# Weighting routed results by tile and adding them to the output rows with accumulating indirect transfers

### Which function is being tuned?

```python
probs = jax.nn.softmax(xt @ Wg, axis=-1)              # 8 experts
topv, topi = jax.lax.top_k(probs, 2)
topv = topv / jnp.sum(topv, axis=-1, keepdims=True)
cw = jnp.zeros((T, E), x.dtype).at[jnp.arange(T)[:, None], topi].set(topv)
h = gelu(jnp.einsum('td,edf->tef', xt, Wu))            # 256 -> 512
y = jnp.einsum('tef,efd->ted', h, Wd)                  # 512 -> 256
moe = jnp.einsum('ted,te->td', y, cw)
shared = gelu(xt @ W1) @ W2
x = x + jnp.tanh(g_ffn[0]) * (shared + moe)            # xt is layernorm(x)
```

### What was edited?

The scattered rows become 260 wide: beside the 256 features each carries its two experts, the difference of their two logits and its token number. The second block runs all 26 shared tiles first and writes every tile of `X` to the output; the 72 routed tiles follow. For each routed tile a weight for each row is computed with a tanh, applied when the result leaves PSUM, and an indirect transfer issued by GpSimd adds the 128 rows to the output rows in HBM. An add is issued only when the one before it has landed. The load ring has 8 buffers and is freed by the adds; `answers`, the gathers and the mixing are gone. The output gets 128 spare rows for padding. The core of the diff:

```diff
+DW = D + 4
+I1, I2, GP, TK = D, D + 1, D + 2, D + 3
...
+    by_expert = nc.dram_tensor("rows_by_expert", [E * CAP + P, DW], F32).ap()
...
+                        wait(dve, scat[r.slot(4)], r.per(4, 32))
+                        vec.tensor_tensor(extra(r, GP, GP + 1), m8[:, 1:2], m8[:, 0:1], ALU.subtract
...
+                        vec.tensor_copy(extra(r, TK, TK + 1).bitcast(I32), const("token")[:, bass.ds(r.at(1), 1)])
...
-        NS = 4
-        E0, E1 = NS, NS + NJ
-        RING = 5
-        NP = T - ND + NJ
+        E0 = T - ND
+        NP = E0 + NJ
+        RX, RY = 8, 4
         with ExitStack() as c2:
             s2 = lambda name, shape, dt=F32: sb(name, shape, dt, c2)
-            xg = s2("xg", [P, 4, D])
+            xg = s2("xg", [P, RX, DW])
             xgs = s2("xgs", [P, 2, 2, KC, P], F16)
             g = s2("g", [P, 2, F])
             hs = s2("hs", [P, 2, 2, FC, P], F16)
-            yb = s2("yb", [P, 4, D])
-            Y12 = s2("Y12", [P, RING, 2, D])
-            zero = s2("zero", [P, D])
+            yb = s2("yb", [P, RY, D])
+            zero = s2("zero", [P, DW])
...
-            CF = E1 + 1
-
-            PACE = ((0,), (1,), (2,), (3, 4))
-            LOOPS = ((9, 69), (E1 + 4, E1 + 20))
-            LATE = LOOPS[1][0] - CF + (LOOPS[1][1] - LOOPS[1][0]) // UNROLL * RING
-            STEPS = (-4, LOOPS[1][1] + (T - LATE + 1) // 2)
-
-            def sums(s):
-
-                k = 2 * (s - LOOPS[1][1]) + LATE
-                return [Idx(m) for m in ([s - CF] if s < LOOPS[1][1] else [k, k + 1]) if 0 <= m < T]
-
-            def steps2(eng, step, between=lambda: None):
+            LOOPS = ((2, 18), (E0 + 5, E0 + 61))
+            STEPS = (-4, NP + 1)
...
+                def put(t):
+
+                    sp.dma_start(out_d[bass.ds(t.at(P), P), :],
+                                 X[:, bass.ds(t.at(1), 1), :].rearrange("p o d -> p (o d)")).then_inc(written, 16)
+                for t in range(ND):
+                    put(Idx(t))
...
-                        wait(sp, xgt, j.at(1, -3))
-                        r = sp.value_load(ints[0:1, bass.ds(j.at(1), 1)], min_val=0, max_val=E * CAP - P)
-                        sp.dma_start(xg[:, j.slot(4), :], by_expert[bass.ds(r, P), :]).then_inc(xg_in[j.slot(4)], 16)
+                        wait(sp, added, j.at(16, 16 * (1 - RX)))
+                        r = sp.value_load(ints[0:1, bass.ds(j.at(1), 1)], min_val=0, max_val=E * CAP)
+                        sp.dma_start(xg[:, j.slot(RX), :], by_expert[bass.ds(r, P), :]).then_inc(xg_in[j.slot(RX)], 16)
                     p, kind = at(DNS)
-                    if kind == "routed":
-                        j = routed(p)
-                        sp.wait_ge(y_out, j.at(1, 1))
-                        sp.dma_start(answers[bass.ds(j.at(P), P), :], yb[:, j.slot(4), :]
-                                     ).then_inc(stored[j.slot(4)], 16)
-                    for m in ms:
-                        sp.wait_ge(mixed, m.at(1, 1))
-                        sp.dma_start(out_v[bass.ds(m.at(1), 1)].rearrange("o p d -> p (o d)"),
-                                     X[:, bass.ds(m.at(1), 1), :].rearrange("p o d -> p (o d)")
-                                     ).then_inc(written, 16)
+                    if kind == "shared":
+                        sp.wait_ge(s_out, p.at(1, 1))
+                        put(token_tile(p))
...
-                pool.wait_ge(posk_done, 1)
-                for k in range(4):
-                    pool.wait_ge(stored[k], NJ // 4 * 16)
-
-                def place(m):
-
-                    wait(pool, mixed, m.at(1, 1 - RING))
-                    wait(pool, posg_done, m.at(1))
-                    nc.gpsimd.tensor_copy(posg[:, m.slot(RING), :],
-                                          posk[:, bass.ds(m.at(1), 1), :].rearrange("p o d -> p (o d)")
-                                          ).then_inc(posg_done, 1)
-
-                def gather(m):
-                    for a in range(2):
-                        pool.indirect_dma_start(Y12[:, m.slot(RING), a, :], None, answers[:, :],
-                                                bass.IndirectOffsetOnAxis(ap=posg[:, m.slot(RING), a:a + 1], axis=0)
-                                                ).then_inc(y12[m.slot(RING)], 16)
-                for k in range(RING):
-                    place(Idx(k))
-                    if k:
-                        gather(Idx(k - 1))
-                with pool.Fori(0, T // RING - 1) as i:
-                    for k in range(RING):
-                        place(Idx(RING + k, i, RING))
-                        gather(Idx(RING + k - 1, i, RING))
-                for k in range(T // RING * RING, T):
-                    place(Idx(k))
-                    gather(Idx(k - 1))
-                pool.wait_ge(posg_done, T)
-                gather(Idx(T - 1))
+                pool.wait_ge(written, T * 16)
+
+                for j in range(NJ):
+                    pool.wait_ge(y_out, j + 1)
+                    wait(pool, added, 16 * j)
+                    pool.indirect_dma_start(
+                        out_d[:, :], bass.IndirectOffsetOnAxis(ap=xg[:, j % RX, TK:TK + 1].bitcast(I32), axis=0),
+                        yb[:, j % RY, :], None, compute_op=ALU.add).then_inc(added, 16)
...
+                        act.wait_ge(lean_done, j.at(1, 1))
+                        wait(act, share_done, j.at(1, -1))
+                        nc.scalar.activation(lean[:, k:k + 1], lean[:, k:k + 1], ACT.Tanh, scale=-1.0 / WS
+                                             ).then_inc(tanhed, 1)
...
-                        wait(act, stored[j.slot(4)], j.per(4, 16))
-                        nc.scalar.activation(yb[:, j.slot(4), :], yD[p.slot(2)][:, :], ACT.Copy).then_inc(y_out, 1)
+                        act.wait_ge(share_done, j.at(1, 1))
+                        wait(act, added, j.at(16, 16 * (1 - RY)))
+                        nc.scalar.activation(yb[:, j.slot(RY), :], yD[p.slot(2)][:, :], ACT.Copy,
+                                             scale=share[:, j.slot(2):j.slot(2) + 1]).then_inc(y_out, 1)
...
+                        vec.tensor_scalar(first[:, k:k + 1], xg[:, j.slot(RX), I1:I1 + 1],
+                                          of_tile[:, bass.ds(j.at(1), 1)], -0.5, ALU.is_equal, ALU.add
+                                          ).then_inc(first_done, 1)
...
+                        vec.tensor_tensor(lean[:, k:k + 1], first[:, k:k + 1], xg[:, j.slot(RX), GP:GP + 1],
+                                          ALU.mult).then_inc(lean_done, 1)
...
+                        vec.tensor_scalar(share[:, k:k + 1], lean[:, k:k + 1], 1.0, half_gain[:, :], ALU.add, ALU.mult
+                                          ).then_inc(share_done, 1)
...
-    out = nc.dram_tensor("out", (B, L, D), F32, kind="ExternalOutput").ap()
+    out = nc.dram_tensor("out", (T * P + P, D), F32, kind="ExternalOutput").ap()
```

More of the change, by code:

```diff
@@ L101, in tables @@
            np.tile(e8, (P, 1)), np.tile(e8 * CAP, (P, 1)), np.arange(P)[:, None],
-           np.eye(P)[:, :2]]
+           np.eye(P)[:, :2], np.arange(P)[:, None] + P * np.arange(T + 1), np.tile(np.arange(NJ), (P, 1))]
     c16 = [np.eye(P), before, np.ones((P, P))]
@@ L105, in tables @@
             np.ascontiguousarray(np.concatenate(c16, 1).astype(np.float16)))
-C32 = dict(cos=CPB * 2 * D, sin=CPB * 2 * D, smask=D, tri=P, ident=P, e8=E, ebase=E, part=1, pick=2)
+C32 = dict(cos=CPB * 2 * D, sin=CPB * 2 * D, smask=D, tri=P, ident=P, e8=E, ebase=E, part=1, pick=2, token=T + 1, count=NJ)
 C16 = dict(ident=P, before=P, ones=P)
@@ L127, in build @@
     ctx_v = ctx_d.rearrange("b (c p) d -> (b c) p d", p=P)
-    out_v = out_d.rearrange("b (c p) d -> (b c) p d", p=P)
-    by_expert = nc.dram_tensor("rows_by_expert", [E * CAP, D], F32).ap()
-    answers = nc.dram_tensor("answers", [NJ * P, D], F32).ap()
+    by_expert = nc.dram_tensor("rows_by_expert", [E * CAP + P, DW], F32).ap()
     with ExitStack() as ctx:
@@ L154, in build @@
         gains = sb("gains", [P, 2])
-        IDX = sb("IDX", [P, T, 2])
-        POS = sb("POS", [P, T, 2])
-        GAP = sb("GAP", [P, T])
         seen = sb("seen", [P, 2, E], F16)
@@ L192, in build @@
             VS = s1("VS", [P, 2, D], F16)
-            xn2 = s1("xn2", [P, 4, D])
+            xn2 = s1("xn2", [P, 4, DW])
             st6 = s1("st6", [P, 2, 6])
@@ L203, in build @@
             i8 = s1("i8", [P, E], U32)
-            ix = s1("ix", [P, 4, 2])
             one1 = s1("one1", [P, E])
-            gap1 = s1("gap1", [P, 4])
             hot = s1("hot", [P, E], F16)
@@ L577, in step @@
                         wait(act, scat[t.slot(4)], t.per(4, 32))
-                        nc.scalar.activation(xn2[:, t.slot(4), :], X[:, bass.ds(t.at(1), 1), :].rearrange("p o d -> p (o d)"),
+                        nc.scalar.activation(xn2[:, t.slot(4), 0:D], X[:, bass.ds(t.at(1), 1), :].rearrange("p o d -> p (o d)"),
```

(206 more changed lines are left out.)

1 line of the change is left out of this document (removed).

### Where does the old version spend its time?

How to read it: one execution, slowest core, us unless ns; L and a number is a source line. 1 busy time by engine, 2 the same in 40 slices (tenths; PEclk the granted TensorE clock), 3 DMA queues, 4 the chain that set the end, 5 groups by cost and what they waited for, 6 DMA issues and landing times. The chain is left out here.

```text
span 782.7 us, 22382 instructions
## 1 busy us (share of the span) xinstructions
PE 630.4 (81%) x7045; PEld 490.9 (63%) x7046; DVE 508.2 (65%) x1542; ACT 445.6 (57%) x898; POOL 430.6 (55%) x394
## 2 busy tenths in 40 slices
PE   2677887777878777886791999999999999979760
PEld 2456665656656655664580877777777777768650
DVE  6578999999999999999583433333333334246663
ACT  4667877767767777676541455555555555434320
POOL 3378899999999999999873000000000000068885
PEclk9799999999999999999695899999999999989985
DMA  6111121221122122211111222222222222134444
GB/s 238 44 56 54 56 72 53 83 80 60 60 80 80 45 77 80 67 36 54 43 41 41 95 69 81 80 80 80 80 80 80 80 80 81 48 95 142 147 141 127
DMA packets 47952, 62.07 MB, mean 79 GB/s; under 512 B 6818, under 2 KB 38690, under 8 KB 47652
## 3 DMA queue, kind: packets, MB, share of 16 engines
q1 hardware_dynamic: 41764, 44.70, 17.6%
q0 software_dynamic: 6144, 16.79, 6.7%
HBM read 38.39 MB, written 23.07 MB: 79 GB/s over the span
## 5 line engine op out<-in xcount | busy, mean ns | idle before, releaser
L1448 PE MATMUL yD<-WFH,hs 128*128 (+1 forms) x784 | 147.4, 276 | 6.2 <-DVE hs L1329 6.2
L1194 POOL COPY posg<-posk 128x2 int32 (+1 forms) x32 | 7.8, 245 | 260.0 <-DMA answers<-yb 259.7
L393 POOL TENSOR_TENSOR pout<-pin,pexp 128x2 f32<-128x2 f32 x78 | 124.2, 1604 | 24.2 <-DVE pin L730 23.6
L1329 DVE TENSOR_TENSOR hs<-hT,hs 128x512 f16<-128x512 f32 x72 | 49.8, 691 | 107.7 <-ACT hs L1246 107.7
L1448 PE MATMUL yD<-WFL,hs 128*128 (+1 forms) x392 | 108.3, 276 | 0.0
L1422 PE MATMUL uA<-WFH,xgs 128*128 x288 | 97.4, 379 | 0.6 <-issue 0.6
L1448 PEld LDWEIGHTS yD<-WFH,hs 128*128 128x128 f16 x784 | 77.7, 99 | 15.8 <-DVE hs L1329 7.0
L1235 ACT ACTIVATE g<-uA 128x512 f32<-128x512 f32 x72 | 43.0, 597 | 59.2 <-PE uA L1422 59.2
L443 POOL DMA_INDIRECT rows_by_expert<-xn,posi x64 | 64.8, 1012 | 17.5 <-issue 14.9
L1200 POOL DMA_INDIRECT Y<-answers,posg x64 | 65.3, 1020 | 15.1 <-issue 10.3
L645 DVE TENSOR_TENSOR sim<-bS,c 128x512 f32<-128x512 f32 x96 | 63.1, 684 | 10.5 <-PE bR L990 10.0
(11 more groups left out here) (190 smaller groups left out, 1732.6 us busy)
## 6 DMA issues: line engine op xcount, KB each, us to landing
stage<-wf_in SPq DMA_DIRECT2D x36, 256.0 KB, 2.6
xg<-rows_by_expert SPq DMA_DIRECT2D x72, 128.0 KB, 2.0
answers<-yb SPq DMA_DIRECT2D x72, 128.0 KB, 1.7
X<-x_in SPq DMA_DIRECT2D x32, 128.0 KB
ctxb<-ctx_in SPq DMA_DIRECT2D x32, 128.0 KB
out<-X SPq DMA_DIRECT2D x32, 128.0 KB
sim<-wa_in SPq DMA_DIRECT2D x1, 1024.0 KB, 5.3
rot<-c_in SPq DMA_DIRECT2D x1, 1024.0 KB, 7.2
```

Of the source, the lines that this page charges most:

```text
L393: nc.gpsimd.tensor_tensor(pout[:, m.slot(2), a:b], pin[:, m.slot(2), a:b], pexp[:, a:b], ALU.pow).then_inc(done, 1)
L1329: vec.tensor_tensor(flat(hs[:, p.slot(2), 1]), hidden(p, kind), flat(hs[:, p.slot(2), 0]), ALU.subtract).then_inc(h_lo, 1)
L1448: z = mm(yD[p.slot(2)][:, :], st, mo, start=k == 0 and q_ == 0, stop=k == FC - 1 and q_ == 2)
```

### How fast was the old version?

| | before |
|---|---|
| median of three runs | 784.29 us (782.6 to 784.33) |
| the profiled execution's own time | 785.25 us |
| its span in the profile | 782.7 us |
| mean granted TensorE clock | 0.947 |
| TensorE matmul busy | 630.4 us (81%) |
| VectorE busy | 508.2 us (65%) |
| ScalarE busy | 445.6 us (57%) |
| GpSimd busy | 430.6 us (55%) |
| DMA | 62.07 MB, mean 79 GB/s |

### What was expected?

The prediction took the serial chain of adds, not TensorE, to bound the changed kernel: nothing added before about 530 us, then 72 links of 4.5 us, 324 us, giving 854 us, range 808 to 908.

### Faster or slower?

Change in run time: +7.3%.

The changed kernel takes 840.96 us (median of four runs) against 783.88 us before; the ratio is 1.0725, with a 95% interval of 1.0701 to 1.0748. One of the four executions took 1,568.89 us, for a reason that no kept trace shows; it counts in the median only and is left out of the ratio and of all that follows, and the other three lie between 839.49 and 841.49 us.

What follows compares the result with a forecast made beforehand.

Steps and rivals of the forecast that it cites:

- The chain of adds, not TensorE, sets the pace: Routed tiles: each add waits until the previous one has landed, every link estimate exceeding TensorE's 3.26 us; slower had chance 0.92.
- A link of 4.5 us: Serial adds of the routed tiles: at least 3.8 us per link plus 0.7 us for reading the destination.
- 4.16 us as one gather: Chain of waits before the change: the gather was read as running from 689.55 to 693.71, 4.16 us in all.
- The floor of 3.8 us: Any link of the chain: at least 1.0, a gap of 0.3, 2.4 landing and 0.1 to start the next.
- the plain part: The link of the chain without the destination read, estimated at 3.8 us or more.
- the add's surcharge: In each link: an adding transfer also reads its destination, which no row prices, estimated at 0.7 us more.
- A shared tile takes 3.42 us when no routed tile runs beside it: Second block's start: ups wait for the previous tile's split; 26 shared tiles from 438.55 end at about 529 us.
- The first block is moved little: First stage: some tiny VectorE copies change places and scattered rows grow from 1,024 to 1,040 bytes.
- The way out, a link under 3.26 us, ends near 770 us: Routed tiles: TensorE would set the pace, 530 plus 72 x 3.26 plus 5 us; faster had chance 0.06.
- 530 + 72 x 4.5 = 854: Whole kernel: first routed result at about 530 us, then 72 links of 4.5 us, 324 us, giving 854.

### Why the prediction held, and which of its terms were wrong

The main cause: the 72 accumulating transfers run one after the other, each started only when the last has landed. A link takes 4.56 us (3.8 us of landing, counted from GpSimd's instruction, and 0.75 us to start the next), and TensorE needs only 3.26 us for a tile. With two such transfers in flight, into two buffers, the changed kernel took 744.99 us in place of 840.96; the final sum of the buffers was left out. With plain indirect writes in the same serial order, the results overwriting and not adding, it took 756.6 us.

Where the time went, in spans: the kernel before took 782.7 us. With two adds in flight, and the final sum left out, the changed kernel stands at 742.6 us, 40.1 us less; the kernel before with the gathers and the mixing left out stands at 743.8 us, so nearly all of these 40 us are the tail of gathers and mixing. The wait between adds then gives back 71 x (4.56 - 3.22) = 95 us, which makes 837.7 us. The transfer left the end of the kernel, where it was exposed once, and came into every tile, where it is exposed 71 times by 1.3 us.

- **The chain of adds, not TensorE, sets the pace.** Right. In the middle of the routed tiles TensorE is busy for 62.6 of 80 us, where it had been busy for all 80, at a granted clock of 1.00 in both; the 66 adds that ran from 520 to 820 us make 4.55 us each.
- **A link of 4.5 us.** The size was right (4.56), partly by luck: the sum behind it was wrong, with errors that cancelled. I put issue (1.0 us) and a gap (0.3) ahead of the landing, but the landing is counted from the start of the issuing instruction and holds the issue. I had read 4.16 us as one gather, where two overlapped. I took 0.1 us for starting the next transfer; it is 0.75. I took an add for 0.7 us dearer than a plain scatter; in the same place of the same kernel the landing is 3.8 us for an add and 2.6 for a plain write, 1.2 more. The floor of 3.8 us that I gave for any link is refuted: plain writes link at about 3.33 us. So the plain part was 0.5 us too dear and the add's surcharge 0.5 us too cheap. Had the add cost no more than a plain write, the kernel would have been faster than before, and my reading would have forecast it slower.
- **A shared tile takes 3.42 us when no routed tile runs beside it.** Wrong, and the largest error of the sum. That was one step while the pipeline changed from routed to shared tiles, when a wait for VectorE was exposed. In a steady run the down matmuls of one tile fill the wait of the next one's ups: 1.34 + 1.31 = 2.65 us. The rows of the changed kernel's chain of waits, in the middle of the shared tiles:

```profile
471.78 1.34 PE hT L1375 x24
473.12 1.31 PE yD L1407 x12
474.43 1.34 PE hT L1375 x24
475.77 1.31 PE yD L1407 x12
```

  For 26 tiles this is 20 us too much. With the 5 us of the next point it explains most of why the first add came at 506.7 us and not at 530.
- **The first block is moved little.** Nearly right: it ended some 5 us sooner (the count of rows is converted at 423.4 us, at 428.9 before; between 422.3 and 425.0 in the other three kernels with the changed first block, and at 428.9 again in the one with the old block). The diff takes grouped copies of VectorE out of it; that these are the reason was not tested.
- **The way out, a link under 3.26 us, ends near 770 us.** The condition was the right one. With two adds in flight one started every 3.22 us and the kernel took 745 us; with plain writes the link, 3.40 us on average, just missed the condition and the kernel took 757 us. The price of 770 us was too high by the late start of the adds, 23 us.

In all, against 530 + 72 x 4.5 = 854: the first add came 23.3 us sooner, the 71 links between the starts took 4.4 us more (4.56 each, not 4.5), and from the start of the last add to the end of the span it took 7.1 us, where the sum had one more link, 4.5. That is 854 - 23.3 + 4.4 + 2.6 = 837.7 us, the span, whose execution took 839.49 us.

The adds can't be issued freely into one buffer. The Trainium skill, page "DMA: Bandwidth & Descriptors", section "Rules for kernel authors", states that an accumulate reads its destination and writes it later, that another write landing in between is lost, and that one should wait for the earlier transfer's semaphore. No run here shows such a loss, since every kernel kept the wait within a buffer; what the runs show is its price, 4.56 us for each transfer of 128 rows. The same page, section "Anatomy of one DMA — SWDGE (gpsimd) path", fits a transfer on this path at 2.0 us plus bytes / 436e3; by it I estimate 2.3 us for 128 KB. The plain writes agree roughly, with 2.6 us; the adding ones, at 3.8 us, are not covered by it.

### What carries over to other kernels?

Price an ordered transfer by its whole link, from the start of one to the start of the next, and set that beside the period of the loop it sits in: here 4.56 against 3.26 us, 1.3 us exposed 71 times, more than the 39 us tail that it replaced. If the order is needed only within a buffer, two buffers used in turn let two transfers be in flight; here that took the whole exposed wait away, 95 us, but the merging of the buffers, which must cost less than is gained, wasn't measured. Take the period of a stage from its steady part, not from the step in which the pipeline changes over, and look whether two transfers that were waited for together had overlapped.

### What did the runs show of the hardware?

- An indirect transfer of 128 rows of 1 KB that adds to HBM took GpSimd 1.56 us and landed in 3.8 us; the plain write of the same rows in the same place took 0.96 and 2.6 us. With 64 rows the add took 1.40 and 3.1 us.
- The adds move more packets. The profile's row of the software queue reads 13,440 packets after, 6,528 with plain writes and 8,832 with half the rows, and 64 scatters of the first block are in each. In the kernel before without its gathers the 64 scatters are alone in the queue, with 3,072 packets, 48 each. If the slightly wider scatters of the changed kernel take 48 too, an add takes 144, a plain write 48 and an add of 64 rows 80. The bytes that the profile counts are the same for adds and plain writes, 54.25 MB in all and 30.21 MB read from HBM, so a reading of the destination doesn't show in them.

```profile
q0 software_dynamic: 13440, 17.97, 13.1%
```

```profile
q0 software_dynamic: 6528, 17.97, 6.3%
```

- About 0.75 us pass between the landing of one indirect transfer and the start of the GpSimd instruction that waited for it, with adds (0.75 us) and with plain writes (3.33 - 2.6 us) alike.
- Two adding transfers in flight hardly slow each other: they landed in 3.5 to 4.7 us, median 3.9, against 3.6 to 3.9 alone, median 3.8.
- From 560 to 640 us of the changed kernel TensorE kept a granted clock of 1.00 while it idled for 17.4 of 80 us, in waits of at most 1.2 us.
